# A transformer block on one core: where the values of a group are projected and copied in the four-unit cycle

**Profiler page.** How to read it: one execution, slowest core, us unless ns; L and a number is a source line. 1 busy time by engine, 2 the same in 40 slices (tenths; PEclk the granted TensorE clock), 3 DMA queues, 4 the chain that set the end, 5 groups by cost and what they waited for, 6 DMA issues and landing times.

```text
span 286.4 us, 10162 instructions
## 1 busy us (share of the span) xinstructions
PE 245.7 (86%) x3817; PEld 172.0 (60%) x3817; DVE 223.8 (78%) x460; ACT 207.7 (73%) x371; POOL 140.9 (49%) x312
## 2 busy tenths in 40 slices
PE   1837759989989889898989999899898798987995
PEld 1524534766666656566766667667576565555875
DVE  6887875998979879698899998989988877223423
ACT  5318166788877868779788787887878678799840
POOL 8460723644636246363693856748268153441400
PEclk9985997999999999999999999999999999999999
DMA  6075974443535535443242432434224200000112
GB/s 206 8 191 154 218 169 129 123 115 97 146 112 138 136 86 137 110 125 93 76 116 76 125 86 61 114 103 110 76 60 116 58 5 7 3 2 0 37 54 59
DMA packets 34224, 27.45 MB, mean 96 GB/s; under 512 B 4904, under 2 KB 33920, under 8 KB 34176
## 3 DMA queue, kind: packets, MB, share of 16 engines
q1 hardware_dynamic: 32678, 25.54, 34.5%
q10 hardware_dynamic: 1498, 1.26, 1.6%
HBM read 6.46 MB, written 1.06 MB: 26 GB/s over the span
## 4 chain that ended last, share of the span: by engine, by line
PE 51%; DVE 15%; ACT 11%; issue 9%; POOL 8%; DMA 4%; SPq 1%; DVEq 0%; POOLq 0%; ACTq 0%
PE all_ps L548 12%; PE all_ps L483 8%; ACT probs L761 6%; PE score_ps L509 5%; PE keyed_ps L534 5%; PE all_ps L584 4%; DVE neg_max L958 4%; PE all_ps L595 4%; DVE normed L926 3%; PE all_ps L492 3%; POOL rstd L1141 2%; PE all_ps L473 2%; POOL parts L1177 2%; PE all_ps L564 2%; PE all_ps L569 2%
## 5 line engine op out<-in xcount | busy, mean ns | idle before, releaser
L958 DVE TENSOR_REDUCE neg_max<-score_ps 128x8 f32<-128x1024 f32 x96 | 117.3, 1222 | 14.8 <-PE score_ps L509 13.5
L761 ACT ACTIVATE probs<-keyed_ps 128x1024 f32<-128x1024 f32 x96 | 98.3, 1024 | 21.8 <-PE keyed_ps L534 16.6
L548 PE MATMUL all_ps<-probs,values 128*32 128x128 f32 x1536 | 55.5, 278 | 0.4
L548 PEld LDWEIGHTS all_ps<-probs,values 128*32 128x32 f32 x1536 | 38.4, 110 | 18.7 <-issue 9.8
L534 PE MATMUL keyed_ps<-stack_q,stack_k 64*128 64x128 bf16 x768 | 37.9, 217 | 12.6 <-ACT probs L761 10.6
L509 PE MATMUL score_ps<-stack_k,stack_q 62*128 62x128 bf16 x768 | 38.4, 220 | 5.2 <-DVE neg_max L958 2.2
L1157 POOL CAST max_parts<-neg_max 128x16 bf16<-128x16 f32 x48 | 10.1, 210 | 61.1 <-DVE neg_max L958 60.5
L534 PEld LDWEIGHTS keyed_ps<-stack_q,stack_k 64*128 64x128 bf16 x768 | 23.5, 94 | 23.4 <-ACT probs L761 18.0
L509 PEld LDWEIGHTS score_ps<-stack_k,stack_q 62*128 62x128 bf16 x768 | 24.0, 95 | 15.8 <-issue 9.0
L483 PE MATMUL all_ps<-normed_t,w_qk 128*128 128x512 f32 x48 | 30.1, 721 | 0.0
L1172 POOL CAST parts<-rest 128x512 bf16<-128x512 f32 x23 | 14.1, 611 | 28.3 <-DVE rest L950 28.3
(11 more groups left out here) (115 smaller groups left out, 415.3 us busy)
## 6 DMA issues: line engine op xcount, KB each, us to landing
stack_q<-parts SPq DMA_DIRECT2D x72, 128.0 KB, 2.7
stack_k<-parts SPq DMA_DIRECT2D x66, 128.0 KB, 2.8
gate<-gate_d SPq DMA_DIRECT2D x16, 128.0 KB, 3.2
stack_q<-max_rows SPq DMA_DIRECT2D x96, 4.0 KB
xs<-in_x_dram SPq DMA_DIRECT2D x4, 256.0 KB, 3.0
cs<-in_ctx_dram SPq DMA_DIRECT2D x4, 256.0 KB, 3.5
out_dram<-xs SPq DMA_DIRECT2D x8, 128.0 KB, 1.8
stack_k<-parts ACTq DMA_DIRECT2D x6, 128.0 KB, 2.8
```

The lines of the kernel that those rows point to most:

```text
L548: mm = pe.matmul(ps[QUAD * a:QUAD * (a + 1), c * T:(c + 1) * T], values[:, u // PER % STACKS, u % PER * PAIRS + CP * c + a, 2 * e:2 * e + ...
L761: act.activation(probs[:, n % 3, :], keyed_ps[:, :, :].rearrange("t e n -> t (e n)"), ACT.Exp, scale=float(D) ** -0.5).then_inc(probs_read ...
L958: dve.tensor_reduce(neg_max[:, u % 2, :, CP * c:CP * (c + 1)], score_ps[:, :, :].rearrange("t e (a k) -> t e a k", k=T), AX.X, ALU.max, ne ...
```

**Starting point.**

- median of 3 runs: 286.58 us (285.09 to 288.61)
- profiled execution's own time: 288.46 us
- its span: 286.4 us
- TensorE matmul busy: 245.7 us (86%)
- VectorE busy: 223.8 us (78%)
- ScalarE busy: 207.7 us (73%)
- GpSimd busy: 140.9 us (49%)
- mean granted TensorE clock, as a share of full speed: 0.975
- chain that ended last, by engine: PE 51%, DVE 15%, ACT 11%, issue 9%, POOL 8%, DMA 4%

**Computes.**

```python
xq, xkv = _ada_ln(x_q, t_vec, Wss_q, bss_q), _ada_ln(x_kv, t_vec, Wss_kv, bss_kv)
q = (xq @ Wq + bq).reshape(B, Lq, nh, dh)
kv = (xkv @ Wkv + bkv).reshape(B, Lkv, 2, nh, dh)            # k = kv[:, :, 0], v = kv[:, :, 1]
attn = softmax(einsum('bqhd,bkhd->bhqk', q, k) / sqrt(dh))
x = x_q + einsum('bhqk,bkhd->bqhd', attn, v).reshape(B, Lq, H) @ Wp + bp
...
x = x + gate_a * (self_attention(modulate(_ln(x), shift_a, scale_a)) @ W_proj + b_proj)
x = x + cross_attention(_ln(x), _ln(context)) @ W_cproj + b_cproj
h = gelu(modulate(_ln(x), shift_m, scale_m) @ W_mlp1 + b_mlp1) @ W_mlp2 + b_mlp2
x = x + gate_m[:, None] * h
```

**Patch.** The value projection of a group (`project_v`, eight float32 matmul passes) moves from the tick of remainder 1 to the next one, remainder 2 (offset -7 becomes -6), and there from after the query projection to ahead of the turn of the sums and of the second half of the keyed scores. ScalarE's copy of the values out of PSUM (`copy_values`) moves to the same tick, between its two exponentials. The order in which the banks of PSUM are taken follows. No instruction is added or taken away.

```diff
@@ at_tick: the order in which banks are taken
             uses += [("k", g)] * (g is not None)
+            g = attention(front(tick, -6))
+            uses += [("v", g)] * (g is not None)
             uses += [("out", tick - 1)] * unit(tick - 1)
             uses += [("down", n) for n in range(B // 2) if DOWN_AT[n] == tick]
             g = attention(front(tick, -8))
             uses += [("q", g)] * (g is not None)
-            g = attention(front(tick, -7))
-            uses += [("v", g)] * (g is not None)
             uses += [("turn", tick - 1)] * unit(tick - 1)
@@ TensorE
                 if g is not None:
                     project_qk(g, 1)
+                g = attention(front(tick, -6))
+                if g is not None:
+                    project_v(g)
                 if unit(tick - 1):
                     turn_summed(tick - 1)
                 if unit(tick):
@@
                 if g is not None:
                     project_qk(g, 0)
-                g = attention(front(tick, -7))
-                if g is not None:
-                    project_v(g)
                 if unit(tick - 1):
                     turn_attn(tick - 1)
@@ ScalarE
                     modulate(g, 1, False)
+                g = attention(front(tick, -6))
+                if g is not None:
+                    copy_values(g)
                 if unit(tick):
                     exponentials(tick, 1)
@@
                     normalise_act(g, 0)
-                g = attention(front(tick, -7))
-                if g is not None:
-                    copy_values(g)
                 g = front(tick, -9)
```

**Effect.** New time over old: 1.0102, so slower.

| | before | after |
|---|---|---|
| median | 286.98 us (4 runs) | 290.16 us (4 runs) |
| lowest to highest | 285.09 to 288.61 us | 289.15 to 291.56 us |
| ratio | | 1.0102, 95% interval 1.0064 to 1.0140 |
| profiled execution, its span | 288.46, 286.4 us | 289.15, 287.1 us |
| PE, DVE, ACT busy | 245.7, 223.8, 207.7 us | 243.1, 220.7, 208.4 us |

What follows compares the result with a forecast made beforehand. The prediction saw a pipeline running from engine to engine with little slack, VectorE nearly as late as TensorE. Ten cycles times about 0.45 us gave 4.5 us on 286.6: 291.0 us, range 286.0 to 295.0 us.

Steps and rivals of the forecast that it cites:

- Little to be had where the projection left: End of the remainder 1 tick: removing the 1.16 us projection brings the next tick forward by at most about 0.2 us.
- Division and second row maximum 0.6 us later: VectorE, remainder 2 tick: sums' turn ends near 128.3, so division, residual, maxima copy and second row maximum come 0.6 us later.
- Most of that kept: Next tick's first row maximum follows on VectorE without a gap, so most of the 0.6 us delay stays; about 0.45 us per cycle.
- Second keyed scores 0.4 us later: TensorE, remainder 2 tick: projection fills the 0.46 us hole, pushing these scores back about 0.6, less 0.2 gained: 0.4 us.
- the copy between the exponentials nearly free: ScalarE, remainder 2 tick: its 593 ns copy mostly fits into the time it waits for the second keyed scores.
- The way to the other side: TensorE limits remainder 1, gaining 1.16 us; next tick's 0.4 to 0.6 loss vanishes in GpSimd waits: 280.5 us; over 2% faster 0.06.

**Why the prediction of a small loss was right, and where its size was off.**

**The main cause.** A tick is one step of the pipeline, told by the remainder of its number by 4, and its length is the distance between the starts of ScalarE's first exponentials; four ticks are a cycle. The value projection was moved out of a tick in which it cost about 0.2 us (remainder 1) into one in which it stands ahead of two things that other engines wait for (remainder 2). There it lengthens the tick by 0.5 to 0.8 us, while the tick that it left becomes 0.22 us shorter. In the middle layer the tick grew from 3.84 to 4.56 us, over two paths.

The shorter path goes over ScalarE: the second keyed scores, and with them the second exponential, come 0.42 us later. With the turn of the sums put back ahead of the projection in the changed kernel, VectorE's division did not wait, and still the tick was 0.57 us longer than before, with the second exponential 0.58 us later.

The longer path goes over VectorE. Its division waits for the turn of the sums, which now comes behind the projection: that turn made late alone, with the projection left in its old tick, delayed the division by 0.96 us and lengthened this tick from 3.84 to 4.63 us and the kernel to 295.86 us (ratio 1.0321). With only VectorE's order changed in the changed kernel, so that most of its 0.52 us of waiting is used, the tick fell from 4.56 to 4.25 us and the kernel took 288.11 us (ratio to the kernel before 1.0065, where the change has 1.0102; the intervals overlap, so it is the tick that shows it). So of the 0.72 us about 0.4 us come with the late second exponential, and VectorE's late chain adds 0.3 us.

**Little to be had where the projection left: right.** The forecast was at most 0.2 us per cycle, because VectorE's second row maximum ends that tick just behind TensorE. Measured: 0.20 to 0.22 us in each of the ten cycles. With the projection cut to two short passes in its old place these ticks were shorter by as much, and the kernel took 285.70 us against 286.76 us (ratio 0.9970, 0.9937 to 1.0002, not clear of noise), and not nine or ten less as the projection's time on TensorE would suggest.

**Division and second row maximum 0.6 us later: the start of the path right, the term too large, the end another.** They came later by 0.68 us from the tick's first exponential, and so by 0.46 us once the 0.22 us gained ahead of it is taken off. The forecast took the projection's 1.16 us from the timeline as the time by which the turn of the sums is pushed back. That is the time from the start of its first pass to the modelled end of its last. In the changed kernel the next matmul starts 0.89 us after the projection's start, and the turn came 0.95 us later after the first exponential than before the change (1.18 instead of 0.23 us). The Trainium skill (Perfetto Trace Analysis, Tensor Engine Instruction (MATMUL, LD_WEIGHTS)) says that the end of a TensorE instruction in the profile is estimated and not observed; this trace fits that, with 1.06 us of recorded duration and 0.89 us from start to start. The forecast also let the delay run on over the second row maximum to VectorE's first row maximum of the next tick, without a gap. There is a gap of 0.19 us, in which VectorE waits for TensorE's scores; TensorE was held up by the wait told next.

**A wait that the forecast missed.** With the projection ahead of the turn of the sums, the ring of four banks gives the turn of the attention the bank of the same tick's row maxima, and TensorE waits for VectorE to copy them, 0.53 us in each cycle, 5.3 us in all. In the changed kernel this wait ends last. The next scores start 0.26 us after the end of VectorE's second row maximum, straight behind TensorE's attention passes; where TensorE does wait for a row maximum, one tick earlier, it starts 0.05 us after its end, and with the turn of the sums alone made late, where this bank wait does not occur, 0.06 us after it. So the row maximum alone would have let the scores start 0.2 us earlier, and the bank makes up about 0.2 us of the 0.72 us. This is an estimate from the trace: the run with VectorE's order changed took the bank wait away together with part of the row maximum's delay, and none took it away alone. It also means that the forecast's 0.6 us stood near the 0.5 us by which the scores came later, net of the gain, in part by luck: the row maximum alone accounts for about 0.3 us of it.

**Most of that kept: half wrong.** A cycle lost 0.34 us in the two cross layers and 0.24 us in the self layer. Before the change each of the ten cycles had a wait for GpSimd, and a later start made it shorter before it made the cycle longer. In the cross layers ScalarE waited in the tick of remainder 2 for the offset of a normalisation, so that the next tick's first exponential started 0.23 us after its scores were done; that tick grew by 0.53 us and not by 0.72. In the self layer TensorE waited in the tick of remainder 3 for the split of the row maxima, ahead of turning them, and 0.25 to 0.3 us came back there. One of each, of the kernel before:

```profile
111.58 0.88 ACT L727 ACTIVATE normed<-xs,offset,rstd 128x128 f32<-128x128 f32 x2 [0.26 <-POOL offset L1148]
...
165.56 0.23 PE L518 MATMUL all_ps<-ident_b,max_parts 128*128 128x128 bf16 x1 [0.24 <-POOL max_parts L1159]
```

The lines of these waits, of the kernel before (us in total, times, longest):

```profile
ACT normed L727 <- POOL offset L1148: 5.9, 7, 4.3
...
PE all_ps L518 <- POOL max_parts L1159: 2.3, 6, 0.7
```

The same lines of the changed kernel:

```profile
PE all_ps L518 <- POOL max_parts L1159: 2.1, 2, 1.9
...
ACT normed L727 <- POOL offset L1148: 1.0, 1, 1.0
```

Seven and six such waits became one and two, and those left lie ahead of the first exponential: the waits of all ten cycles are gone. That they gave the time back is read from the traces; no run took them away by itself. So a cycle lost 0.24 to 0.34 us instead of 0.45 us, ten of them 3.0 us instead of 4.5 us, and 290.16 us was measured where 291.0 us was forecast.

**Second keyed scores 0.4 us later, and the copy between the exponentials nearly free: the right path, the term too large.** The forecast had 0.6 us for the push and took 0.2 us off for the gain; its own figures, 1.16 us of work into a hole of 0.46 us, give 0.70 us. Measured: the second keyed scores and the second exponential started 0.42 us later after the first exponential (the exponential at 1.94 instead of 1.52 us), 0.20 us net of the gain; it is the projection's 0.89 us from start to start, less the hole, that fits. The copy ends at about the time when the keyed scores are done, so it hardly adds to that (in tick 26 the copy runs from 162.16 to 162.76, the scores end at 162.68, the exponential starts at 162.72). What the forecast did not say is that this is a path of its own. With the turn put ahead of the projection, the division no longer waits, but the copy then comes later and moves the second exponential to 2.10 us, and the tick is still 4.41 us; the kernel takes 287.06 us then (1.0027, 0.9998 to 1.0056), the same as before within noise.

**The way to the other side: its first half did not happen, its second did in part.** It had TensorE alone limit the tick of remainder 1, with 1.16 us to be gained there. In that tick TensorE stands idle for 0.36 us after the change, waiting for VectorE's row maximum. It also had the loss of the next tick disappear in waits for GpSimd; about 0.2 to 0.25 us a cycle did.

**What to carry to other kernels.**

Before work is moved out of a tick, look at which other engine ends that tick almost as late: the gain is the distance to it (here 0.22 us for a projection of 0.9 to 1.0 us), not the length of the work. Then look at what stands behind the new place in the same engine's order and who waits for it; filling a 0.46 us hole with 0.9 us of work delayed the turn of the sums for VectorE, and 0.5 to 0.8 us was lost. A new place in the order also changes which earlier use a rotating buffer is taken from: list the ring again and look for a reader that comes later than the new taker; here that was a wait of 0.53 us in each cycle, and about 0.2 us of the longer tick.

**What the runs showed of the hardware.**

The recorded duration of a group of matmuls is longer than the time that it takes from the next ones: the eight passes of the projection are recorded with 1.16 us before the change and 1.06 us after it, and the next matmul of TensorE starts 1.00 and 0.89 us after their start. For what a move costs, read the starts.

VectorE keeps to the program's order even when ready work stands behind a wait. With the change it stood 0.52 us before the division, while the residual and the copy of the maxima behind it could have run; with the two put ahead they started right after the row maximum in the self layer. The Trainium skill (PSUM — Partial Sum Buffer, Engine vs sequencer instructions) says that the queues of VectorE and ScalarE are strictly first in, first out; the trace agrees, with that 0.52 us.
